# Second-layer sum of an interaction kernel: which engine closes each tile's x2, and how the pieces are shared

## The edit

All tiles but the last now have six pieces on VectorE and four on ScalarE; before, tiles 0, 2, 4 and 6 had five and five. In these seven tiles GpSimd adds the two halves of `acc` to the two halves of its own sum and then adds those two, which gives x2; VectorE's two operations per tile are gone. The last tile keeps the old way. `sum_d` of tile j stands after piece 6 of tile j+1, and ScalarE's copy of its result after piece 9.

```diff
--- before.py
+++ after.py
@@ -46,7 +46,7 @@
-KINDS = ["svsvsvsvsv", "svsvsvsvvv"] * 3 + ["svsvsvsvsv", "ssvsvsvvvv"]
+KINDS = ["svsvsvsvvv"] * (TILES - 1) + ["ssvsvsvvvv"]
 STEPS = [(j, i) for j in range(TILES) for i in range(NG)]
 V_STEPS = [(j, i) for j, i in STEPS if KINDS[j][i] == "v"]
@@ -69,12 +69,8 @@
 SEL_BY_POOL = [(1, 4), (4, PT)]
 X1L_AT = {(1, 1): 1}
 Y1_AT = {(2, 1): 1}
-SUM_AT = {(2, 0): 0, (3, 0): 1, (4, 0): 2, (5, 0): 3, (6, 0): 4, (7, 0): 5, (7, 9): 6}
-STORE_AT = {(2, 4): 0, (3, 4): 1, (4, 4): 2, (5, 4): 3, (6, 4): 4, (7, 3): 5, (7, 9): 6}
-FOLD_AT = {(j + 1, 1): [j] for j in range(TILES - 2)}
-FOLD_AT[7, 2] = [6]
-FINISH_AT = {(j + 1, 7): [j] for j in range(TILES - 2)}
-FINISH_AT[7, 4] = [6]
+SUM_AT = {(j + 1, 6): j for j in range(TILES - 1)}
+STORE_AT = {(j + 1, 9): j for j in range(TILES - 1)}
 QUADS = 4
 BH = B // 2
 Y3_AT = (6, 2)
@@ -125,7 +121,7 @@
         acc = [sb(f"acc{i}", [P, CHAINS * M]) for i in range(2)]
         prod = [[sb(f"prod{i}_{g}", [P, GF * M]) for g in range(S_MAX[i])] for i in range(2)]
         first_group = sb("first_group", [P, GF * M])
-        q = [sb(f"q{i}", [P, M]) for i in range(2)]
+        q = sb("q", [P, M])
         x2 = [sb(f"x2{i}", [P, M]) for i in range(2)]
@@ -175,7 +171,8 @@
         s_full = sem("s_full")
         s_done = sem("s_done")
         first_sum_ready = sem("first_sum_ready")
-        sum_ready = sem("sum_ready")
+        fold_ready = sem("fold_ready")
+        last_x2_ready = sem("last_x2_ready")
         adds_done = [sem(f"adds_done{j}") for j in range(TILES)]
         q_ready = sem("q_ready")
         x2_ready = sem("x2_ready")
@@ -303,7 +300,10 @@
             def sum_d(j):
-                pe.wait_ge(x2_ready, j + 1)
+                if j == TILES - 1:
+                    pe.wait_ge(last_x2_ready, 1)
+                else:
+                    pe.wait_ge(x2_ready, j + 1)
                 if j == 0:
                     pe.wait_ge(xd_loaded, 16)
                 if j < 2:
@@ -390,7 +390,7 @@
             def wait_until_free(j, g):
                 if j >= 2 and g == len(S_OF[j - 2]) - 1:
-                    act.wait_ge(q_ready, j - 1)
+                    act.wait_ge(x2_ready, j - 1)
                 elif j >= 2 and g < len(S_OF[j - 2]):
                     act.wait_ge(adds_done[j - 2], added_at(j - 2, g))
@@ -482,7 +482,7 @@
                 f, n = PIECES[i]
                 if i == V_OF[j][0] and j >= 2:
-                    dve.wait_ge(sum_ready, j - 1)
+                    dve.wait_ge(x2_ready, j - 1)
                 if i == V_OF[j][0] and j in A_TILES:
                     dve.wait_ge(s_done, S_AT[j, KINDS[j].index("a")] + 1)
@@ -504,18 +504,15 @@
                         op = dve.scalar_tensor_tensor(a, src, x, a, ALU.mult, ALU.add)
                     op.then_inc(v_ops, 1)
-            def fold(j):
+            def fold_last():
+                j = TILES - 1
                 dve.wait_ge(v_ops, V_OPS[V_AT[j, V_OF[j][-1]] + 1])
-                if j >= 2:
-
-                    dve.wait_ge(S_full, j - 1)
+                dve.wait_ge(S_full, j - 1)
                 dve.tensor_tensor(x2[j % 2][:, :], acc[j % 2][:, 0:M], acc[j % 2][:, M:2 * M],
-                                  ALU.add).then_inc(sum_ready, 1)
-
-            def finish_x2(j):
-                dve.wait_ge(sum_ready, j + 1)
-                dve.wait_ge(q_ready, j + 1)
-                dve.tensor_tensor(x2[j % 2][:, :], x2[j % 2][:, :], q[j % 2][:, :], ALU.add).then_inc(x2_ready, 1)
+                                  ALU.add).then_inc(fold_ready, 1)
+                dve.wait_ge(fold_ready, 1)
+                dve.wait_ge(q_ready, 1)
+                dve.tensor_tensor(x2[j % 2][:, :], x2[j % 2][:, :], q[:, :], ALU.add).then_inc(last_x2_ready, 1)
             dve.memset(xhl[F // 32 * 32:REST_ROW, :].bitcast(F32), 0.0).then_inc(gap_ready, 1)
             dve.wait_ge(sel_loaded, 16)
@@ -540,14 +537,9 @@
                     rest_x1(X1L_AT[j, i])
                 if (j, i) in Y1_AT:
                     sum_y1(Y1_AT[j, i])
-                for tile in FOLD_AT.get((j, i), []):
-                    fold(tile)
-                for tile in FINISH_AT.get((j, i), []):
-                    finish_x2(tile)
                 if (j, i) == Y3_SUM_AT:
                     sum_y3(0)
-            fold(TILES - 1)
-            finish_x2(TILES - 1)
+            fold_last()
             sum_y3(1)
         @block.gpsimd
@@ -579,11 +571,17 @@
                 p = prod[j % 2][adds[-1][0]]
                 pool.wait_ge(adds_done[j], len(adds))
                 pool.tensor_tensor(p[:, 0:HALF], p[:, 0:HALF], p[:, HALF:2 * HALF], ALU.add).then_inc(adds_done[j], 1)
+                pool.wait_ge(adds_done[j], len(adds) + 1)
+                if j == TILES - 1:
+                    pool.tensor_tensor(q[:, :], p[:, 0:M], p[:, M:2 * M], ALU.add).then_inc(q_ready, 1)
+                    return
+                pool.wait_ge(v_ops, V_OPS[V_AT[j, V_OF[j][-1]] + 1])
+                pool.tensor_tensor(p[:, 0:HALF], p[:, 0:HALF], acc[j % 2][:, :], ALU.add).then_inc(adds_done[j], 1)
                 if j >= 2:
-                    pool.wait_ge(x2_ready, j - 1)
-                pool.wait_ge(adds_done[j], len(adds) + 1)
-                pool.tensor_tensor(q[j % 2][:, :], p[:, 0:M], p[:, M:2 * M], ALU.add).then_inc(q_ready, 1)
+                    pool.wait_ge(S_full, j - 1)
+                pool.wait_ge(adds_done[j], len(adds) + 2)
+                pool.tensor_tensor(x2[j % 2][:, :], p[:, 0:M], p[:, M:2 * M], ALU.add).then_inc(x2_ready, 1)
             pool.memset(zeros[:, :], 0.0).then_inc(zeros_ready, 1)
             pool.wait_ge(sel_loaded, 16)
```

## What the kernel has to compute

```python
B, F0, D = (256, 39, 16)      # r_inputs is (512, 39, 16); three layers of 128 filters
x0 = inputs
xk = inputs
outs = []
for W in filters:
    b, f, d = x0.shape
    g = xk.shape[1]
    z = jnp.einsum('bfd,bgd->bfgd', x0, xk).reshape(b, f * g, d)
    cur = jnp.einsum('bpd,pm->bmd', z, W)
    outs.append(cur)
    xk = cur
result = jnp.concatenate(outs, axis=1)
return jnp.sum(result, axis=-1)
```

## Baseline

| | |
|---|---|
| time, median of 2 runs | 105.73 us (104.52 to 106.94) |
| profiled execution: time, span of its slowest core | 105.35 us, 103.5 us |
| spans of the 8 cores | 101.2 to 103.5 us |
| TensorE busy | 91.5 us (88%) |
| VectorE busy | 73.1 us (71%) |
| ScalarE busy | 54.2 us (52%) |
| GpSimd busy | 61.7 us (60%) |
| chain that ended last | TensorE 61%, VectorE 25%, DMA 4%, ScalarE 4% |

### Profiler output for the unedited kernel

How to read it: one execution, slowest core, us unless ns; L and a number is a source line. 1 busy time by engine, 2 the same in 40 slices (tenths; PEclk the granted TensorE clock), 3 DMA queues, 4 the chain that set the end, 5 groups by cost and what they waited for, 6 DMA issues and landing times.

```text
span 103.5 us, 1728 instructions; the slowest of 8 cores (101.2 to 103.5 us)
## 1 busy us (share of the span) xinstructions
PE 91.5 (88%) x538; PEld 67.3 (65%) x538; DVE 73.1 (71%) x215; ACT 54.2 (52%) x175; POOL 61.7 (60%) x65
## 2 busy tenths in 40 slices
PE   6905999999999999799899899899899984998970
PEld 6902454454478888578688678678678863867860
DVE  3094726666328879999968998969991868599402
ACT  5403791050078888439849449849443693761210
POOL 1093299994005989927877936886934189386000
PEclk9996559999899999999999999999999999999999
DMA  2899999899300000000000000000000000000000
GB/s 69 227 237 294 329 324 353 288 355 339 157 0 6 3 3 0 0 0 13 0 0 0 6 0 0 3 0 3 0 0 6 0 0 10 0 0 0 0 19 6
DMA packets 3573, 7.89 MB, mean 76 GB/s; under 512 B 773, under 2 KB 1221, under 8 KB 3436
## 3 DMA queue, kind: packets, MB, share of 16 engines
q1 hardware_dynamic: 3460, 7.76, 24.0%
q10 hardware_dynamic: 104, 0.02, 0.1%
HBM read 7.68 MB, written 0.10 MB: 75 GB/s over the span
## 4 chain that ended last, share of the span: by engine, by line
PE 61%; DVE 25%; DMA 4%; issue 4%; ACT 4%; DVEq 0%; ACTq 0%
DVE acc L504 10%; PE l1bank L270 7%; DVE x L518 7%; PE Sbank L270 6%; PE vbank L300 6%; PE vbank L302 5%; PE vbank L301 5%; PE l1bank L335 5%; PE sbank L296 4%; PE sbank L298 4%; PE sbank L297 4%; DMA selraw<-selects 4%; PE Sbank L315 4%; DVE xhl L449 3%; PE sbank L261 2%
## 5 line engine op out<-in xcount | busy, mean ns | idle before, releaser
L411 ACT ACTIVATE prod<-sbank,xcol 128x128 f32<-128x128 f32 x144 | 41.2, 369 | 20.2 <-PE sbank L298 17.5
L574 POOL TENSOR_TENSOR prod<-prod,prod 128x512 f32<-128x512 f32 x28 | 36.1, 1290 | 23.4 <-ACT prod L411 20.6
L504 DVE SCALAR_TENSOR_TENSOR acc<-vbank,xcol,acc 128x128 f32<-128x128 f32 x152 | 42.4, 340 | 4.9 <-PE vbank L302 4.7
L300 PE MATMUL vbank<-w1h,x1l 128*128 128x512 f32 (+1 forms) x37 | 15.4, 417 | 0.5 <-DVE acc L504 0.5
L302 PE MATMUL vbank<-w1l,x1h 128*128 128x512 f32 (+1 forms) x37 | 14.1, 380 | 0.0
L301 PE MATMUL vbank<-w1h,x1h 128*128 128x512 f32 (+1 forms) x37 | 14.0, 378 | 0.0
L564 POOL TENSOR_TENSOR w1l<-w1raw,w1h 128x512 fp32r<-128x512 f32 (+1 forms) x10 | 12.1, 1248 | 2.8 <-ACT w1h L367 2.8
L296 PE MATMUL sbank<-w1h,x1h 128*128 128x512 f32 x33 | 13.5, 410 | 0.0
L298 PE MATMUL sbank<-w1h,x1l 128*128 128x512 f32 x33 | 12.9, 392 | 0.0
L297 PE MATMUL sbank<-w1l,x1h 128*128 128x512 f32 x33 | 12.9, 390 | 0.0
L497 DVE TENSOR_SCALAR acc<-vbank,xcol 128x128 f32<-128x128 f32 x16 | 4.8, 342 | 7.3 <-PE vbank L302 5.7
(11 more groups left out here) (61 smaller groups left out, 110.6 us busy)
## 6 DMA issues: line engine op xcount, KB each, us to landing
w1raw<-w SPq DMA_DIRECT2D x9, 256.0 KB, 7.5
w2raw<-w SPq DMA_DIRECT2D x4, 512.0 KB, 13.5
xd<-xdiag SPq DMA_DIRECT2D x1, 1280.0 KB, 11.0
w0pair<-w SPq DMA_DIRECT2D x3, 256.0 KB, 4.8
w2raw<-w SPq DMA_DIRECT2D x1, 448.0 KB, 15.2
w1raw<-w SPq DMA_DIRECT2D x1, 192.0 KB, 7.9
xrow<-xrows SPq DMA_DIRECT2D x1, 156.0 KB
xcol<-xcols SPq DMA_DIRECT2D x1, 156.0 KB, 7.5
```

The lines of the kernel that those rows point to most:

```text
L300: pe.matmul(out, l, wh, start=True, stop=False)
L411: op = act.activation(out[:, e * M:(e + 1) * M], sbank[k % RING][:, e * M:(e + 1) * M], ACT.Copy, scale=xcol[:, j * F + f + e:j * F + f + ...
L504: op = dve.scalar_tensor_tensor(a, src, x, a, ALU.mult, ALU.add)
L574: pool.tensor_tensor(p[:, :], o[:, :], p[:, :], ALU.add).then_inc(adds_done[j], 1)
```

## Timing with the edit

The edit saved 4.9% of the run time.

The change made the kernel faster: 100.43 us (median, 99.11 to 100.84) against 105.60 us for the kernel before in the same runs, a ratio of 0.951 (95% interval 0.945 to 0.957).

The account below looks back on a forecast made before the run. TensorE was taken to set layer 2's pace; of its 3.8 + 0.5 us of idle time about 3.5 us was counted as going, so 105.7 - 3.5 = 102.2 us, range 100.8 to 104.3 us.

Parts of the forecast that it names:

- TensorE sets the pace and stands still for x2 in every tile: Layer 2: TensorE is the busiest engine, but once per tile its weight load and matmul at sum_d wait for VectorE's finish.
- The idle time that would go: TensorE in layer 2: 3.8 us idle in six x2 waits plus 0.5 us for a PSUM bank, about 3.5 us counted.
- The price of a stop: TensorE at sum_d: the gain was counted from idle matmul time alone, 2.8 + 1.0 = 3.8 us in six waits.
- The finish of x2 was held up by GpSimd: VectorE's finish averaged 945 ns where about a third was due; probably GpSimd's own additions held it, a delay that goes too.
- VectorE gets over 2 us less to do: VectorE: about 6.6 us of finish and the fold go, 16 piece operations add 4.5 us; over 2 us less in all.
- GpSimd closes x2 in time: GpSimd's tile takes 6.1 us, under TensorE's; x2 ready about 3 us after a tile's last matmul, wanted after about 4.8 us.
- The feared wait: VectorE ends acc late, GpSimd's extra additions start late, sum_d waits about 1 us in seven tiles: 108 us; slower chance 0.04.

## Afterwards

### Why the prediction was right in its mechanism and too low in its gain

The main cause of the 5.2 us is that TensorE, which sets the pace of layer 2, no longer stops once per tile for x2. Moving only the matmuls that use x2 two pieces later, with VectorE still folding and finishing, took the old kernel from 105.28 to 100.73 us, a ratio of 0.954 (0.946 to 0.962), against 0.951 (0.945 to 0.957) and 100.43 us with the whole change: as far as the intervals can tell, the stops were all of the gain.

- **TensorE sets the pace and stands still for x2 in every tile: right.** A tile took 7.88 us with a stop and 7.27 us without one.
- **The idle time that would go: right in size, and in part by luck.** It was forecast that of 3.8 + 0.5 = 4.3 us of idle matmul time about 3.5 us would go, the rest being kept for a stop that also hangs on ScalarE's part in the first half of layer 3 and for the last tile's end on VectorE. After the change 0.7 us is left, so 3.6 us went. But the longest old stop, 1.71 us, is gone whole; what is left is a new stop in the last tile.
- **The price of a stop: this step failed.** The forecast took the idle time that the list of waits shows for all that a stop costs. Each stop costs some 0.24 us more. With six stops for x2 and one for a PSUM bank gone, that is about 7 x 0.24 = 1.7 us, less 0.1 us that the new one in the last tile costs beyond its idle time. 3.6 + 1.6 = 5.2 us, and 5.2 were measured. In the profiled executions the second half of layer 3 starts 5.5 us sooner (92.37 against 97.86 us), but 0.3 us of that were there before layer 2's second piece (29.02 against 29.33 us, on different cores); that leaves 5.2 us for layer 2. The price was confirmed in the other direction: with those matmuls placed three pieces earlier than the change has them, tiles ended by stops of 0.55, 0.88 and 0.55 us took 0.77, 1.14 and 0.79 us longer than tiles without one (106.63 us in all).
- **Where the 0.24 us lies.** In a stream, matmuls of 512 columns start every 0.23 us but each is drawn 0.40 us long, since as drawn it overlaps the next. Idle time is counted only from the end of the last one, so 0.17 us of lost issue are drawn as busy. The pair behind a stop then takes 0.41 us instead of 0.30 us until the next matmul starts. Together that is 0.28 us. The tiles give 0.22 to 0.26 us against the changed kernel's 7.27 us; with the old order of work a tile without a stop took 7.24 us, which gives 0.25 to 0.27 us. The ends are modelled by the profile; the start times bear the sum. The Trainium skill (TensorE: Matmul & The Clock Gate, Single matmul latency) puts the part of a lone warm bf16 matmul's time that does not scale with its columns at 166 ns. The 0.17 us are of that size, but as they hang on a modelled end, they are no check of it.
- **The finish of x2 was held up by GpSimd: right, and now shown.** It was forecast that an addition of 0.95 us on average that should take a third was held by GpSimd's own additions. One finish in the kernel before ran from 58.02 to 59.18 us while a GpSimd addition ran from 57.74 to 59.03 us (the two lines below). With one of its inputs in PSUM for three tiles, the same addition took 0.28 us beside GpSimd's additions, exactly those three tiles lost their stops, and the kernel took 103.41 us against 104.86. The Trainium skill (SBUF — State Buffer, Who interferes with whom) says that a VectorE instruction with two SBUF inputs contends with a GpSimd instruction that reads SBUF, and that one with at most one SBUF input outside the two-port modes does not. The traces agree: 1.12 to 1.38 us with two SBUF inputs in the first five tiles, 0.28 us with one.

```profile
57.74 1.29 POOL L574 TENSOR_TENSOR prod<-prod,prod 128x512 f32<-128x512 f32 x1
...
58.02 1.16 DVE L518 TENSOR_TENSOR x<-x,q 128x128 f32<-128x128 f32 x1
```

- **VectorE gets over 2 us less to do: right in direction, and not what mattered.** Its busy time fell by 5.4 us: the new pieces added 3.6 us (42.4 to 46.0 us) where 4.5 had been reckoned, and the fold, which the forecast did not size, had taken 2.9 us. But the new split of pieces alone, with the old finish, took 104.41 us (ratio 0.994), and GpSimd's finish with the old split took 99.80 us (ratio 0.953). Only the time of x2 counted.
- **GpSimd closes x2 in time: right.** Its additions to x2 of tile 4 ended at 67.47 us (first line below), 3.2 us after the tile's last matmul (about 3 us forecast), and the matmul that needs it started at 68.87 us. Before, x2 of tile 2 came 8.9 us after its tile's last matmul. The feared wait of about 1 us per tile did not come. It does come, at 0.55 us and more, if the matmul is put three pieces earlier. Even so the tail shows the danger, and ScalarE's part in it. The chain that ended last runs from ScalarE's scaling and its copy of layer 3's first half (78.96 to 80.23 us) over VectorE's sums of it to VectorE's accumulators of tile 6. GpSimd waited 2.0 us for these (second line below), started its additions for the last tile that much later, and TensorE's one remaining stop, 0.7 us at 91.52 us, stands at the end of that chain.

```profile
67.01 0.46 POOL L584 TENSOR_TENSOR x<-prod 128x128 f32<-128x128 f32 x1
...
84.29 0.74 POOL L579 TENSOR_TENSOR prod<-prod,acc 128x256 f32<-128x256 f32 x1 [1.98 <-DVE acc L504]
```

What stays open: the changed kernel moved the matmul that uses x2 four pieces earlier than it had been, so there it must be the earlier x2 that helps, but GpSimd's finish was not run with the matmul in its old place. Against the old kernel each of two remedies worked with the finish left on VectorE, a later matmul (all of the gain) and a finish that GpSimd does not hold (in the three tiles that had it).

### What to carry to other kernels

Where an engine that is busy for nearly 90% of the span stops for the same operand in each round, first move the consumer a little later in that engine's order: here one line of the schedule gave as much as handing two operations to another engine. Price a stop of TensorE by the distance between starts with and without it, not by the idle time alone; here a stop shown as 0.36 to 0.39 us of idle time cost about 0.62 us. And look for VectorE additions with two SBUF inputs that take several times as long as others of their size beside a busy GpSimd: put one input in PSUM, or give them slack.

### What was not expected of the hardware

A stop of TensorE costs a nearly constant 0.22 to 0.27 us beyond the idle time shown, whichever engine it waits for (VectorE in the old kernel, GpSimd with the earlier sum) and for stops of 0.36 to 0.88 us.

With x2 in time, a tile takes 7.24 to 7.28 us whether VectorE has five pieces of it or six, and whether VectorE or GpSimd closes x2.

VectorE's scaling operations, which read one large operand from PSUM and one from SBUF, took 0.34 us each in every trace with GpSimd's additions beside them, while the addition with both in SBUF took up to 1.40 us.
